# Two residual adds of an 8-core transformer layer move from VectorE to GpSimd

## The chip, the cores and the metric

The kernel runs on all 8 cores of one Trainium2 chip. Each core works alone on its own 1024 of the 8192 tokens; no data goes between cores. The time is the device time of the slowest core, in microseconds (us).

## What is computed

One layer in "sandwich" form: layernorm, attention, layernorm, residual add; then layernorm, feed-forward, layernorm, residual add. Cut to its end, which is what the change touches:

```python
def _layernorm(x, axis=-1, eps=1e-5):
    m = jnp.mean(x, axis=axis, keepdims=True)
    v = jnp.var(x, axis=axis, keepdims=True)
    return (x - m) / jnp.sqrt(v + eps)
...
x = L0_attn_x                                  # (1, 8192, 4096) float32
x = x + _layernorm(_L0_attn_ref(_layernorm(x), wq, wk, wv, wo))
x = x + _layernorm(_L0_ffn_ref(_layernorm(x), W_base, b_base, W_gate, W_thr, b_thr, A_w, B_w))
return x
```

The attention has 32 query heads and 8 key/value heads of 128, with a window of 512 tokens. The feed-forward is a 4096 x 4096 matmul with bias plus a gated sum of 8 rank-16 adapters.

## The kernel before

A core's 1024 tokens are 8 tiles of 128 tokens (`tt` is the tile, `p = tt % 2` its buffer); a tile is a row buffer of 128 partitions x 4096 float32, 2 MB. The program is a chain of blocks, each with one hand-written instruction list per engine. Semaphores carry the order: `c_x.inc(instruction)` raises one when the instruction is done, `wait_ge` and `c_x.wait` hold the engine's list until it has a value. Within a list the order is the program's. The blocks in order:

- Layernorm of the input, key/value projection, query projection with attention, output projection. The last writes its result to `attn_s` in device memory and leaves the statistics of each tile in `bn6a`.
- b4 (lines 634 to 839), a loop over the 8 tiles. SP's list loads `a_row` (the attention result, L660) and `x_row` (the input, L664), waits for the tile's residual add and stores `x1_row` (L668). ScalarE normalizes `a_row` into `lt_row` (L777), of which there is one buffer only. VectorE adds `x_row` and `lt_row` to `x1_row` (L738), takes its statistics (L741, L744), writes the normalized row as bf16 to `x2n_bf` (L748), copies 32 transposed 128x128 pieces out of PSUM into `x2nT` (L754), and does the small steps of the gating of the tile before (`v_gating`). TensorE transposes (L826) and multiplies with the gate and adapter weights `hcat` (L832); it waits for `hcat` before its first transpose. GpSimd's list holds one instruction, the load of `hcat` (L675), a transfer of 4096 short rows. The trace writes both `x1_row` and `x_row` as `x_row`.
- b5 (lines 872 to 961): the 4096 x 4096 matmul, fed by weight loads that GpSimd issues (L885 to L890) after SP has seen everything before finished (`c_bar4`).
- b6 (lines 972 to 1038), again 8 tiles. SP loads `f_row` (L987) when the normalization two tiles earlier is done, then `x1r` (L991), and stores `y_row` of two tiles earlier (L995, for the last two L999), these when the add two tiles earlier is done. VectorE finishes the tile's statistics (L1010, L1012), ScalarE normalizes `f_row` into the single buffer `lt5` (L1036), VectorE adds `x1r` and `lt5` to `y_row` (L1019). The add waits for the load of its `x1r` and for the store of its `y_row` buffer two tiles earlier. GpSimd has no list here.

Of the kernel before, what the change touches and what calls it, by code (L numbers as in the profile page):

```python
# [19 lines left out]
NT_OWN = 8  # L20
# [40 lines left out]
def build_nc(phases=6, dump=False, sub=99, dumpscratch=False):  # L61
# [37 lines left out]
    c_anorm = C("anorm"); c_vadd = C("vadd"); c_ax1d = DmaCtr(nc, "ax1d")  # L99
# [7 lines left out]
    c_anorm5 = C("anorm5"); c_vy = C("vy"); c_ayd = DmaCtr(nc, "ayd")  # L107
# [39 lines left out]
    with (  # L147
# [13 lines left out]
        @b1.sync  # L161
        def _(sy):
            sy.dma_start(iden[:], idend).then_inc(c_ldi.sem, 16)
            sy.dma_start(btr[:], btrd).then_inc(c_ldb.sem, 16)
            for i in range(NT_ALL):
                if i >= 2:
                    sy.wait_ge(c_axn.sem, i - 1)
                c_ldx.inc(sy.dma_start(x_sb[:, i % 2, :],
                                       xs[i * 128:(i + 1) * 128, :]), i)
# [464 lines left out]
    with (  # L634
# [36 lines left out]
        @b4.gpsimd  # L671
        def _(g):
            g.wait_ge(c_twog.sem, 64)
            c_awod.wait_all(g, 64)
            c_ldgh.inc(g.dma_start(  # L675
                hcat[:].rearrange("p (dc j) -> p dc j", dc=32),
                hct.rearrange("dc p j -> p dc j")), 16)

        def v_gating(v, tt):
            hs = hslice(tt)  # L680
# [38 lines left out]
        @b4.vector  # L719
        def _(v):  # L720
            v.wait_ge(c_twog.sem, 64)
            c_awod.wait_all(v, 64)
            for tt in range(NT_OWN):
                p = tt % 2
                v.wait_ge(c_vwos.sem, 56 + tt + 1)
                if tt >= 2:
                    v.wait_ge(c_anorm.sem, tt - 1)
                c_vagg.inc(v.bn_aggr(cols3[:, p, 4:6], bn6a[:, tt, :, :]))
                v.wait_ge(c_ainv3.sem, tt + 1)
                c_vnmi3.inc(v.tensor_scalar(cols3[:, p, 2:3], cols3[:, p, 4:5],  # L730
                                            cols3[:, p, 1:2], -1.0,
                                            ALU.mult, ALU.mult))
                v.wait_ge(c_anorm.sem, tt + 1)
                c_ldxr.wait(v, tt)
                if tt >= 2:
                    v.wait_ge(c_vx2n.sem, tt - 1)
                    c_ax1d.wait(v, tt - 2)
                c_vadd.inc(v.tensor_add(x1_row[:, p, :], x_row[:, p, :], lt_row[:]))  # L738
                v.wait_ge(c_vadd.sem, c_vadd.val)
                for ch in range(8):  # L740
                    c_vbs2.inc(v.bn_stats(bn6b[:, p, ch, :],  # L741
                                          x1_row[:, p, ch * 512:(ch + 1) * 512]))
                v.wait_ge(c_vbs2.sem, c_vbs2.val)
                c_vbnb.inc(v.bn_aggr(bn2b[:, p, 0:2], bn6b[:, p, :, :]))  # L744
                v.wait_ge(c_ainv2.sem, tt + 1)
                if tt >= 1:
                    v.wait_ge(c_tx2t.sem, 8 * tt)
                c_vx2n.inc(v.tensor_scalar(x2n_bf[:], x1_row[:, p, :],  # L748
                                           bn2b[:, p, 0:1], bn2b[:, p, 3:4],
                                           ALU.subtract, ALU.mult))  # L750
                for g in range(8):
                    gi = tt * 8 + g
                    v.wait_ge(c_tx2t.sem, gi + 1)
                    c_vx2e.inc(v.tensor_copy(  # L754
                        x2nT3[:, 4 * g:4 * g + 4, tt * 128:(tt + 1) * 128],
                        ps_t3b[:, gi % 2, :].rearrange("p (c t) -> p c t", c=4)))
                if tt >= 1:
                    v_gating(v, tt - 1)
            v_gating(v, NT_OWN - 1)

        @b4.scalar
        def _(s):
            c_awod.wait_all(s, 64)
            s.wait_ge(c_vini.sem, 2)
            for tt in range(NT_OWN):
                p = tt % 2
                s.wait_ge(c_vagg.sem, tt + 1)
                c_aln3.inc(s.activation(cols3[:, p, 0:1], cols3[:, p, 5:6], AF.Ln,
                                        bias=epsc[:], scale=1.0))
                s.wait_ge(c_aln3.sem, c_aln3.val)  # L770
                c_ainv3.inc(s.activation(cols3[:, p, 1:2], cols3[:, p, 0:1],
                                         AF.Exp, bias=0.0, scale=-0.5))
                s.wait_ge(c_vnmi3.sem, tt + 1)
                c_lda.wait(s, tt)
                if tt >= 2:
                    s.wait_ge(c_vadd.sem, tt - 1)
                c_anorm.inc(s.activation(lt_row[:], a_row[:, p, :], AF.Identity,  # L777
                                         bias=cols3[:, p, 2:3],
                                         scale=cols3[:, p, 1:2]))

                s.wait_ge(c_vbnb.sem, tt + 1)
                c_aln2b.inc(s.activation(bn2b[:, p, 2:3], bn2b[:, p, 1:2], AF.Ln,
                                         bias=epsc[:], scale=1.0))
                s.wait_ge(c_aln2b.sem, c_aln2b.val)
                c_ainv2.inc(s.activation(bn2b[:, p, 3:4], bn2b[:, p, 2:3],
                                         AF.Exp, bias=0.0, scale=-0.5))
                if tt >= 1:
                    ttp = tt - 1
                    hs = hslice(ttp)
                    s.wait_ge(c_vg1.sem, ttp + 1)  # L790
                    s.wait_ge(c_vg3.sem, ttp)
                    s.activation(g8[:], hs[:, 128:136], AF.Exp,
                                 bias=gcols[:, 0:1], scale=1.0,
                                 accum_out=gcols[:, 1:2])
                    c_ag2.inc(s.activation(gcols[:, 3:4], hs[:, 136:137], AF.Exp,
                                           bias=nbtr[:], scale=-1.0), 2)
            ttp = NT_OWN - 1
            hs = hslice(ttp)
            s.wait_ge(c_vg1.sem, ttp + 1)
            s.wait_ge(c_vg3.sem, ttp)  # L800
            s.activation(g8[:], hs[:, 128:136], AF.Exp,
                         bias=gcols[:, 0:1], scale=1.0,
                         accum_out=gcols[:, 1:2])
            c_ag2.inc(s.activation(gcols[:, 3:4], hs[:, 136:137], AF.Exp,
                                   bias=nbtr[:], scale=-1.0), 2)
# [166 lines left out]
    with (  # L972
# [8 lines left out]
        def _(sy):  # L981
# [18 lines left out]
                                       y_row[:, tt % 2, :]), tt)  # L1000
            c_ayd.wait_all(sy, NT_OWN)

        @b6.vector
        def _(v):
            v.wait_ge(c_bar5.sem, 1)
            for tt in range(NT_OWN):
                p = tt % 2
                if tt >= 2:
                    v.wait_ge(c_anorm5.sem, tt - 1)
                c_vagf.inc(v.bn_aggr(cols5[:, p, 4:6], bn6f[:, tt, :, :]))  # L1010
                v.wait_ge(c_ainv5.sem, tt + 1)
                c_vnmi5.inc(v.tensor_scalar(cols5[:, p, 2:3], cols5[:, p, 4:5],  # L1012
                                            cols5[:, p, 1:2], -1.0,
                                            ALU.mult, ALU.mult))
                v.wait_ge(c_anorm5.sem, tt + 1)
                c_ldx1.wait(v, tt)
                if tt >= 2:
                    c_ayd.wait(v, tt - 2)
                c_vy.inc(v.tensor_add(y_row[:, p, :], x1r[:, p, :], lt5[:]))  # L1019

        @b6.scalar
        def _(s):
            s.wait_ge(c_bar5.sem, 1)
            for tt in range(NT_OWN):
                p = tt % 2
                s.wait_ge(c_vagf.sem, tt + 1)
                c_aln5.inc(s.activation(cols5[:, p, 0:1], cols5[:, p, 5:6], AF.Ln,
                                        bias=epsc[:], scale=1.0))
                s.wait_ge(c_aln5.sem, c_aln5.val)
                c_ainv5.inc(s.activation(cols5[:, p, 1:2], cols5[:, p, 0:1],  # L1030
                                         AF.Exp, bias=0.0, scale=-0.5))
                s.wait_ge(c_vnmi5.sem, tt + 1)
                c_ldf.wait(s, tt)
                if tt >= 2:
                    s.wait_ge(c_vy.sem, tt - 1)
                c_anorm5.inc(s.activation(lt5[:], f_row[:, p, :], AF.Identity,  # L1036
                                          bias=cols5[:, p, 2:3],
                                          scale=cols5[:, p, 1:2]))
# [78 lines left out]
```

## Time and profile before

| what | us |
|---|---|
| two runs | 3566.22 and 3597.54, median 3581.88 |
| the profiled execution | 3570.05 |
| its span on the slowest core (core 3) | 3568.5 |
| spans of the eight cores | 3535.0 to 3568.5 |
| busy time, PE | 2497.2 (70%) |
| busy time, DVE (VectorE) | 919.0 (26%) |
| busy time, ACT (ScalarE) | 568.1 (16%) |
| busy time, POOL (GpSimd) | 55.4 (2%), 71 instructions |

The profile names engines as in the table, SP's queue is SPq, and L738 is line 738 of the kernel. Busy times are shares of the whole span; the two blocks that the change touches are b4, about 2583 to 2878 us, and b6, about 3417 us to the end. In "out<-in" a group writes the first name from the second. What stands in square brackets behind an instruction is how long its engine sat idle before it and what ended that.

### The profile page before, as it was taken

How to read it: one execution, taken by the hardware profiler on the slowest of the kernel's cores; microseconds unless marked ns; L12 is line 12 of the kernel's file. 1: busy time of each engine (PE TensorE's matmuls, PEld its weight loads, DVE VectorE, ACT ScalarE, POOL GpSimd, SP SyncE). 2: the span in 40 equal slices, each digit the busy share in tenths (PEclk: the TensorE clock that was granted, in tenths of full speed). 3: DMA queues.
4: the chain of work that ended last, by engine and by line, in shares of the span. 5: the costliest groups of instructions: out<-in, count | busy, mean ns of one | idle time of the engine just before them, and what ended most of it. 6: DMA issues, size and time to landing. Idle time of an engine off the chain costs nothing. (4 is left out here: it accounts for less than half of the span.)

```text
span 3568.5 us, 34860 instructions; the slowest of 8 cores (3535.0 to 3568.5 us)
## 1 busy us (share of the span) xinstructions
PE 2497.2 (70%) x12648; PEld 1221.2 (34%) x12648; DVE 919.0 (26%) x1572; ACT 568.1 (16%) x1107; POOL 55.4 (2%) x71
## 2 busy tenths in 40 slices
PE   2399986777776766777777549999912239999920
PEld 1244433333333333333333324444412114444400
DVE  6700012222223332222222241110146610000012
ACT  2300002222222222222222201000111100000021
POOL 0000000000000000000000000000000000000000
PEclk9999997767666667767767559999955569999965
DMA  6322222111111111111111176567155473555279
GB/s 181 126 44 52 48 43 46 30 30 28 21 27 30 30 30 30 30 30 30 30 30 18 26 136 119 102 114 129 55 190 212 165 124 80 105 108 97 69 225 348
DMA packets 171077, 300.41 MB, mean 84 GB/s; under 512 B 74784, under 2 KB 140320, under 8 KB 156704
## 3 DMA queue, kind: packets, MB, share of 16 engines
q0 software_dynamic: 77104, 120.66, 21.1%
q1 hardware_dynamic: 93808, 177.52, 14.5%
q8 instruction: 107, 1.75, 0.2%
q14 instruction: 58, 0.48, 0.0%
HBM read 343.33 MB, written 75.50 MB: 117 GB/s over the span
## 5 line engine op out<-in xcount | busy, mean ns | idle before, releaser
L434 PE MATMUL ps_q<-xnT_own,wq_bf 128*128 128x512 bf16 x2048 | 502.1, 408 | 44.6 <-ACT qT L492 29.8
L915 PE MATMUL ps_f<-wb_bf,x2nT 128*128 128x512 bf16 x2048 | 456.1, 381 | 46.0 <-DMA wb_bf<-wbt 46.0
L589 PE MATMUL ps_wo<-wo_bf,oT 128*128 128x512 bf16 x2048 | 445.1, 381 | 33.0 <-DMA wo_bf<-wot 33.0
L457 DVE CAST ptT<-ps_pt 128x640 bf16<-128x640 f32 x255 | 210.2, 825 | 998.0 <-PE ps_pt L407 998.0
L407 PE MATMUL ps_pt<-iden,pt 128*128 128x128 bf16 x1280 | 165.1, 287 | 336.6 <-ACT pt L503 336.6
L434 PEld LDWEIGHTS ps_q<-xnT_own,wq_bf 128*128 128x128 bf16 x2048 | 210.6, 105 | 323.7 <-issue 124.9
L589 PEld LDWEIGHTS ps_wo<-wo_bf,oT 128*128 128x128 bf16 x2048 | 201.0, 98 | 276.8 <-issue 37.1
L915 PEld LDWEIGHTS ps_f<-wb_bf,x2nT 128*128 128x128 bf16 x2048 | 195.9, 98 | 289.2 <-issue 64.3
L407 PEld LDWEIGHTS ps_pt<-iden,pt 128*128 128x128 bf16 x1280 | 109.2, 124 | 386.1 <-issue 386.1
L421 PE MATMUL ps_o<-v_sb,ptT 128*128 128x128 bf16 x1280 | 158.7, 279 | 53.9 <-DVE ptT L457 47.8
L283 PE MATMUL ps_kv<-xnT_halo,wkv_bf 128*128 128x512 bf16 x512 | 195.0, 381 | 1.1 <-DVE xnT_own L208 1.1
L286 PE MATMUL ps_kv<-xnT_own,wkv_bf 128*128 128x512 bf16 x512 | 195.0, 381 | 0.0
L289 PE MATMUL ps_kv<-xnT_own,wkv_bf 128*128 128x512 bf16 x512 | 194.9, 381 | 0.0
L950 DVE BATCH_NORM_STATS2 bn6f<-stg 128x6 f32<-128x512 f32 x64 | 44.4, 694 | 488.7 <-ACT stg L939 488.7
L826 PE MATMUL ps_t3b<-iden,x2n_bf 128*128 128x128 bf16 x256 | 36.1, 301 | 185.2 <-DVE x2n_bf L748 131.6
L503 ACT ACTIVATE pt<-ps_sb,scols 128x640 bf16<-128x640 f32 x128 | 101.7, 794 | 372.8 <-DVE scols L465 372.8
L503 ACT ACTIVATE pt<-ps_sa,scols 128x640 bf16<-128x640 f32 x128 | 101.7, 794 | 347.4 <-DVE scols L465 347.4
L620 DVE BATCH_NORM_STATS2 bn6a<-stg 128x6 f32<-128x512 f32 x64 | 44.4, 694 | 434.4 <-ACT stg L603 434.4
L421 PEld LDWEIGHTS ps_o<-v_sb,ptT 128*128 128x128 bf16 x1280 | 106.8, 121 | 110.3 <-issue 103.0
L242 PE MATMUL ps_t<-iden,xn_bf 128*128 128x128 bf16 x384 | 54.2, 302 | 121.2 <-ACT xn_bf L226 88.0
L465 DVE TENSOR_REDUCE scols<-ps_sa 128x1 f32<-128x640 f32 x128 | 105.2, 822 | 54.0 <-PE ps_sa L400 54.0
L465 DVE TENSOR_REDUCE scols<-ps_sb 128x1 f32<-128x640 f32 x128 | 105.3, 823 | 20.2 <-PE ps_sb L400 20.2
(117 smaller groups left out, 1912.1 us busy)
## 6 DMA issues: line engine op xcount, KB each, us to landing
wq_bf<-wqt POOLq DMA_DIRECT2D x32, 1024.0 KB, 8.0
wo_bf<-wot POOLq DMA_DIRECT2D x8, 4096.0 KB, 31.6
wb_bf<-wbt POOLq DMA_DIRECT2D x8, 4096.0 KB, 28.3
x_sb<-xs SPq DMA_DIRECT2D x12, 2048.0 KB, 9.0
attn_s<-stg SPq DMA_DIRECT2D x64, 256.0 KB, 3.0
a_row<-attn_s SPq DMA_DIRECT2D x8, 2048.0 KB, 11.7
x_row<-xs SPq DMA_DIRECT2D x8, 2048.0 KB, 16.7
x_s<-x_row SPq DMA_DIRECT2D x8, 2048.0 KB, 7.1
```

Source lines behind the costliest of these rows:

```text
L242: mi = t.matmul(ps_t[:, gi % 2, q * 128:(q + 1) * 128], xn_bf[:, dc * 128:(dc + 1) * 128], iden[:], start=True, stop=True)
L283: t.matmul(ps_kv[:, j % 2, 0:512], lhs, xnT_halo[:, dc * 512:(dc + 1) * 512], start=(dc == 0), stop=(dc == NDC - 1))
L286: t.matmul(ps_kv[:, j % 2, 512:1024], lhs, xnT_own[:, dc * 1024:dc * 1024 + 512], start=(dc == 0), stop=(dc == NDC - 1))
L289: mi = t.matmul(ps_kv[:, j % 2, 1024:1536], lhs, xnT_own[:, dc * 1024 + 512:(dc + 1) * 1024], start=(dc == 0), stop=(dc == NDC - 1))
L407: mi = t.matmul(ps_pt[:, j * 128:(j + 1) * 128], pt[:, u % 2, j * 128:(j + 1) * 128], iden[:], start=True, stop=True)
L421: mi = t.matmul(pso[:, :], ptT[:, u % 2, j * 128:(j + 1) * 128], v_sb[:, mt * 1024 + kv * 128:mt * 1024 + (kv + 1) * 128], start=(j == 0), ...
L434: mi = t.matmul(ps_q[:, :], wq_bf[:, h % 2, dc * 128:(dc + 1) * 128], xnT_own[:, dc * 1024 + tc * 512:dc * 1024 + (tc + 1) * 512], start=( ...
L457: c_vpte.inc(v.tensor_copy(ptT[:, (u - 1) % 2, :], ps_pt[:]))
L465: c_vnm.inc(v.reduce_max(scols[:, u % 2, 0:1], (ps_sa if u % 2 == 0 else ps_sb)[:, 0:640], axis=AX.X, negate=True))
L503: c_aexp.inc(s.activation(pt[:, u % 2, :], (ps_sa if u % 2 == 0 else ps_sb)[:, 0:640], AF.Exp, bias=scols[:, u % 2, 0:1], scale=1.0, accum ...
L589: mi = t.matmul(ps_wo[:, tt, :], oT3[:, oc, tt * 128:(tt + 1) * 128], wo_bf[:, db % 2, oc * 512:(oc + 1) * 512], start=(oc == 0), stop=(oc ...
L915: t.matmul(ps_f[:, tt, :], x2nT3[:, dc, tt * 128:(tt + 1) * 128], wb_bf[:, ob % 2, dc * 512:(dc + 1) * 512], start=(dc == 0), stop=False)
```

## The change

The residual adds of b4 and of b6 leave VectorE's list and go to GpSimd's, with the waits that they had. The operands, shapes and types are the same. In b4 VectorE now waits for the add of its tile before the statistics; in b6 it waits for nothing of the adds. ScalarE's two normalizations wait for the add of the tile directly before (`tt >= 1`, `tt`) and no longer for that of two tiles before. In b6 GpSimd gets a list of its own.

```diff
--- before.py
+++ after.py
@@ -675,6 +675,14 @@
             c_ldgh.inc(g.dma_start(
                 hcat[:].rearrange("p (dc j) -> p dc j", dc=32),
                 hct.rearrange("dc p j -> p dc j")), 16)
+            for tt in range(NT_OWN):
+                p = tt % 2
+                g.wait_ge(c_anorm.sem, tt + 1)
+                c_ldxr.wait(g, tt)
+                if tt >= 2:
+                    g.wait_ge(c_vx2n.sem, tt - 1)
+                    c_ax1d.wait(g, tt - 2)
+                c_vadd.inc(g.tensor_add(x1_row[:, p, :], x_row[:, p, :], lt_row[:]))
 
         def v_gating(v, tt):
             hs = hslice(tt)
@@ -730,13 +738,7 @@
                 c_vnmi3.inc(v.tensor_scalar(cols3[:, p, 2:3], cols3[:, p, 4:5],
                                             cols3[:, p, 1:2], -1.0,
                                             ALU.mult, ALU.mult))
-                v.wait_ge(c_anorm.sem, tt + 1)
-                c_ldxr.wait(v, tt)
-                if tt >= 2:
-                    v.wait_ge(c_vx2n.sem, tt - 1)
-                    c_ax1d.wait(v, tt - 2)
-                c_vadd.inc(v.tensor_add(x1_row[:, p, :], x_row[:, p, :], lt_row[:]))
-                v.wait_ge(c_vadd.sem, c_vadd.val)
+                v.wait_ge(c_vadd.sem, tt + 1)
                 for ch in range(8):
                     c_vbs2.inc(v.bn_stats(bn6b[:, p, ch, :],
                                           x1_row[:, p, ch * 512:(ch + 1) * 512]))
@@ -772,8 +774,8 @@
                                          AF.Exp, bias=0.0, scale=-0.5))
                 s.wait_ge(c_vnmi3.sem, tt + 1)
                 c_lda.wait(s, tt)
-                if tt >= 2:
-                    s.wait_ge(c_vadd.sem, tt - 1)
+                if tt >= 1:
+                    s.wait_ge(c_vadd.sem, tt)
                 c_anorm.inc(s.activation(lt_row[:], a_row[:, p, :], AF.Identity,
                                          bias=cols3[:, p, 2:3],
                                          scale=cols3[:, p, 1:2]))
@@ -1000,6 +1002,17 @@
                                        y_row[:, tt % 2, :]), tt)
             c_ayd.wait_all(sy, NT_OWN)
 
+        @b6.gpsimd
+        def _(g):
+            g.wait_ge(c_bar5.sem, 1)
+            for tt in range(NT_OWN):
+                p = tt % 2
+                g.wait_ge(c_anorm5.sem, tt + 1)
+                c_ldx1.wait(g, tt)
+                if tt >= 2:
+                    c_ayd.wait(g, tt - 2)
+                c_vy.inc(g.tensor_add(y_row[:, p, :], x1r[:, p, :], lt5[:]))
+
         @b6.vector
         def _(v):
             v.wait_ge(c_bar5.sem, 1)
@@ -1012,11 +1025,7 @@
                 c_vnmi5.inc(v.tensor_scalar(cols5[:, p, 2:3], cols5[:, p, 4:5],
                                             cols5[:, p, 1:2], -1.0,
                                             ALU.mult, ALU.mult))
-                v.wait_ge(c_anorm5.sem, tt + 1)
-                c_ldx1.wait(v, tt)
-                if tt >= 2:
-                    c_ayd.wait(v, tt - 2)
-                c_vy.inc(v.tensor_add(y_row[:, p, :], x1r[:, p, :], lt5[:]))
+
 
         @b6.scalar
         def _(s):
@@ -1031,8 +1040,8 @@
                                          AF.Exp, bias=0.0, scale=-0.5))
                 s.wait_ge(c_vnmi5.sem, tt + 1)
                 c_ldf.wait(s, tt)
-                if tt >= 2:
-                    s.wait_ge(c_vy.sem, tt - 1)
+                if tt >= 1:
+                    s.wait_ge(c_vy.sem, tt)
                 c_anorm5.inc(s.activation(lt5[:], f_row[:, p, :], AF.Identity,
                                           bias=cols5[:, p, 2:3],
                                           scale=cols5[:, p, 1:2]))
```

## Rows read from the trace of the kernel before

**Rows 1.** Cores: microseconds from first to last instruction, mean granted TensorE clock.

```profile
core 3: 3568.5 us, clock 0.787
...
core 5: 3567.1 us, clock 0.788
core 6: 3562.8 us, clock 0.788
```

**Rows 2.** Stretches, microseconds: busy PE, PEld, DVE, ACT, POOL; PEclk, DMA share, GB/s.

```profile
2583.00:2878.00 295.00, 68.88 (x520) 52.34 (x520) 171.66 (x344) 43.73 (x65) 1.67 (x1) 0.53 0.48 175
...
3417.00:3568.50 151.50, 0.00 (x0) 0.00 (x0) 39.08 (x23) 35.67 (x25) 0.00 (x0) 0.50 0.97 332
```

**Rows 3.** Groups by line, 2580 to 2885: busy, mean ns | idle before, releaser.

```profile
L738 DVE TENSOR_TENSOR x_row<-x_row,lt_row 128x4096 f32<-128x4096 f32 x8 | 35.4, 4425 | 43.4 <-ACT lt_row L777 30.6 <-DMA x_row<-xs 12.7
...
L777 ACT ACTIVATE lt_row<-a_row,cols 128x4096 f32<-128x4096 f32 x8 | 30.4, 3801 | 11.3 <-DMA a_row<-attn_s 7.4 <-DVE cols L730 3.9
```

**Rows 4.** Timeline, tile 2 of b4: start, duration, engine, line [idle before <- releaser].

```profile
2667.20 3.80 ACT L777 ACTIVATE lt_row<-a_row,cols 128x4096 f32<-128x4096 f32 x1 [0.52 <-DVE cols L730]
2671.30 4.43 DVE L738 TENSOR_TENSOR x_row<-x_row,lt_row 128x4096 f32<-128x4096 f32 x1 [4.31 <-ACT lt_row L777]
...
2675.83 4.25 DVE L741 BATCH_NORM_STATS2 bn6b<-x_row 128x6 f32<-128x512 f32 x7
```

**Rows 5.** Waits in b4, 2580 to 2885: total, times, longest.

```profile
POOL bT_bf L885 <- SPq L899: 297.5, 1, 297.5
```

**Rows 6.** Timeline, tiles 0 and 1 of b4.

```profile
2583.29 1.67 POOL L675 DMA_DIRECT2D hcat<-hct  x1 [111.63 <-DMA attn_s<-stg]
...
2598.25 4.42 DVE L738 TENSOR_TENSOR x_row<-x_row,lt_row 128x4096 f32<-128x4096 f32 x1 [12.71 <-DMA x_row<-xs]
...
2603.59 0.60 SPq L664 DMA_DIRECT2D x_row<-xs  x1
...
2608.89 2.41 DVE L748 TENSOR_SCALAR x2n_bf<-x_row,bn2b 128x4096 bf16<-128x4096 f32 x1 [0.79 <-ACT bn2b L785]
...
2623.36 1.01 PE L826 MATMUL ps_t3b<-iden,x2n_bf 128*128 128x128 bf16 x8 [43.57 <-DMA hcat<-hct]
...
2635.32 4.42 DVE L738 TENSOR_TENSOR x_row<-x_row,lt_row 128x4096 f32<-128x4096 f32 x1 [4.12 <-ACT lt_row L777]
```

**Rows 7.** Timeline of core 5, tile 0 of b4.

```profile
2612.07 2.41 DVE L748 TENSOR_SCALAR x2n_bf<-x_row,bn2b 128x4096 bf16<-128x4096 f32 x1 [0.79 <-ACT bn2b L785]
...
2620.29 1.01 PE L826 MATMUL ps_t3b<-iden,x2n_bf 128*128 128x128 bf16 x8 [37.74 <-DMA hcat<-hct]
```

**Rows 8.** Timeline of core 6, tile 1 of b4.

```profile
2624.17 4.42 DVE L738 TENSOR_TENSOR x_row<-x_row,lt_row 128x4096 f32<-128x4096 f32 x1 [6.38 <-DMA x_row<-xs]
```

**Rows 9.** DMA queues, 2606 to 2607: packets, MB, share.

```profile
q0 software_dynamic: 400, 0.11, 109.4%
```

**Rows 10.** DMA queues, 2614 to 2618.

```profile
q0 software_dynamic: 22, 0.01, 1.4%
```

**Rows 11.** DMA issues, 2603 to 2624: last number is microseconds to landing.

```profile
x_row<-xs SPq DMA_DIRECT2D x1, 2048.0 KB, 19.4
```

**Rows 12.** Stretches of b6, columns as in rows 2.

```profile
3437.00:3457.00 20.00, 0.00 (x0) 0.00 (x0) 5.94 (x6) 8.24 (x6) 0.00 (x0) 0.50 0.99 320
...
3537.00:3557.00 20.00, 0.00 (x0) 0.00 (x0) 4.92 (x3) 4.53 (x4) 0.00 (x0) 0.50 1.00 426
```

**Rows 13.** Waits of b6, 3405 to 3570.

```profile
DVE y_row L1019 <- DMA y<-y_row: 77.0, 6, 15.0
DVE y_row L1019 <- DMA x1r<-x_s: 21.2, 2, 13.9
```

**Rows 14.** Timeline, last two tiles of b6.

```profile
3542.81 4.43 DVE L1019 TENSOR_TENSOR y_row<-x1r,lt 128x4096 f32<-128x4096 f32 x1 [9.59 <-DMA y<-y_row]
...
3548.73 3.80 ACT L1036 ACTIVATE lt<-f_row,cols 128x4096 f32<-128x4096 f32 x1 [0.52 <-DVE cols L1012]
3557.46 4.42 DVE L1019 TENSOR_TENSOR y_row<-x1r,lt 128x4096 f32<-128x4096 f32 x1 [8.93 <-DMA y<-y_row]
```

## The prediction

> **What bounds the kernel now.** I read the spans of the cores first: the slowest is core 3 with 3568.5 us, core 5 is 1.4 us behind it, core 6 5.7 us [rows 1]. A forecast for the slowest core has to follow all three, since a few microseconds change their order. The table of stretches then shows two blocks of different nature [rows 2]. In b4 (295 us) VectorE is busy 171.7 us, TensorE 68.9, ScalarE 43.7, and the DMA engines are half used: no engine is full, so the block is a chain in which one engine waits for the next. In b6 (151.5 us) the DMA share is 0.97 and VectorE is busy 39.1 us: the block is bound by its transfers. The timeline of one tile of b4 gives the chain's shape [rows 4]: normalization on ScalarE 3.80 us, ends at 2671.00; the add starts at 2671.30, ends at 2675.73; the statistics start at 2675.83. Nothing of VectorE's list lies between the add and its reader, and VectorE idled 4.31 us before the add. So each add of b4 lies whole on the chain. The waits of b6 show the contrary [rows 13]: before its 8 adds VectorE idled 77.0 us for earlier stores and 21.2 us for loads, 12.3 us an add.
>
> **The length of an add on GpSimd.** Each of the 16 adds leaves VectorE, where it takes 4.43 us [rows 3], and comes to an engine whose trace has no such instruction: its longest row in b4 is the 1.67 us DMA issue of L675 [rows 6]. I bound it by the nearest rows. From below: ScalarE passes one operand of this size in 3.80 us [rows 3]; with two operands in step at that pace the add would be 0.6 us shorter than now, and no row excludes that. From above: both fetches and the store one behind the other, each a VectorE pass, 3 x 4.43 = 13.3 us. Between them I take two operands fetched in turn with the store hidden, 2 x 4.43 = 8.86 us, an excess of d = 4.43 us an add. It is the middle, and an estimate: VectorE alone has a row for two operands in one pass.
>
> The Trainium skill speaks against the change here. "GPSIMD Engine Reference", section 3.1, puts a two-input float32 add of 2048 elements a partition at 4497 ns on GpSimd and 2293 ns on VectorE, for the reason that GpSimd has one read port for both inputs; its section 4.1 says to keep elementwise work on VectorE. The trace agrees on VectorE's half: 4.43 us [rows 3] for twice the elements. By the page the add is an estimated 8.99 us, and the sum below would grow by 9 x 0.13 = 1.2 us.
>
> **b4, eight adds.** VectorE's list is unchanged but for the add: it reaches the wait for it right after `vnmi3` and has nothing to do meanwhile. Behind that wait stand the statistics, L748, the copies out of PSUM and the gating, for which TensorE and ScalarE wait. So the whole excess falls on the chain: 8 x 4.43 = +35.4 us. The hand-over: ScalarE to VectorE took 0.30 us in the row shown, the add to its reader on the same engine 0.10 us [rows 4]. I take the first unchanged with GpSimd as receiver and the second as 0.2 us across engines: 8 x 0.1 = +0.8 us. SP's store of `x1_row` and the next tile's two loads start 4.4 us later, as does all that uses them, so they stay hidden. On GpSimd only the weight loads of b5 stand behind the adds, and they wait 297.5 us for SP's barrier [rows 5]: nothing.
>
> **b4, tile 0.** `hcat` is issued at 2583.29 [rows 6]. From 2606 to 2607 its queue moved 400 packets [rows 9], and once the store and the two loads issued after the first add (until 2603.59 [rows 6]) were running it moved 22 packets in 4 us [rows 10]. Its rest crawls behind them; TensorE could begin only at 2623.36, though `x2n_bf` was done at 2611.30 [rows 6], 12.1 us before. With the longer add these three transfers start 4.4 us later; at 400 packets a us the rest is through by then, and TensorE starts when `x2n_bf` is ready. Core 3 gains up to 11.8 us (0.3 us is the normal hand-over). The next limit is `x_row` of tile 1, 19.4 us from issue to landing [rows 11]: it was issued at 2603.59, so with the shift it lands at 2603.6 + 4.4 + 19.4 = 2627.4, and add 1 at 2635.3 + 4.5 - 11.8 = 2628.0 just misses a wait. On core 6, where `hcat` was in time, add 1 had 6.38 us of idle time before it, for `x_row` [rows 8], against 4.31 us where only the normalization ends it [rows 4]: the load cost it 2.1 us. If it costs core 3 as much, the gain is 9.7 us; I take the middle, 10.7. On core 5 TensorE began at 2620.29, `x2n_bf` was done at 2614.48 [rows 7]: it gains 5.8 less 0.2, 5.6 us. Core 6 gains nothing from `hcat`'s landing, but its loads of tile 1 no longer share the DMA engines with the last of it: 0 to 2.1 us, of which I take 2.
>
> **b6.** The DMA share is 0.99 in an early stretch and 1.00 in a late one [rows 12]. A longer add delays the load and the store issued after it by 4.4 us, but the queue holds those of the other buffer meanwhile, and the bytes are the same. An add had 12.3 us of idle time before it on average and 9.6 and 8.9 at the last two [rows 13, 14]; these absorb 4.4. ScalarE's new wait for add `tt - 1` is no new order: before, `vnmi5` of a tile stood behind that add on VectorE. At the end: add 6 starts at 3542.8 and would end at 3551.8, the normalization of tile 7 at 3555.7, still before the store at 3557.4 that add 7 waits for [rows 14]. Then add 7 has no cover, nor has its store: +4.4 and 0.1 for the hand-over, +4.5 us. If the cover of the others is gone, each second add (one buffer's cycle) puts its 4.4 on the path: +13.3 us more.
>
> **Sum.** Common: 35.4 + 0.8 + 4.5 = 40.7 us. Core 3: 3568.5 + 40.7 - 10.7 = 3598.5. Core 5: 3567.1 + 40.7 - 5.6 = 3602.2. Core 6: 3562.8 + 40.7 - 2 = 3601.5. The slowest is core 5; with the 1.6 us by which the execution exceeds its span, 3603.8, rounded to 3604, against 3570.05 of the same execution: +0.95%. That execution lies between the two runs (3566.2 and 3597.5), 12 us under their median; a median of new runs can stand as much above mine.
>
> **Rivals.**
> - A, `hcat` stays late. The crawl on one DMA engine would then be that engine's own, not the other transfers' doing. For it: few packets remained, yet they took 16 us. Against: on core 6 it did not happen. Core 3: 3568.5 + 40.7 + 1.6 = 3611.
> - B, the adds of b6 come into the open, since the queue runs dry when issues come late: 3604 + 13 = 3617. Against: share 0.99 and idle time of 12.3 us.
> - C, GpSimd needs three passes, 13.3 us: 9 x 8.86 + 0.9 = 80.6 us on core 6 less 2: 3562.8 + 78.6 + 1.6 = 3643, +2.05%. It decides for "slower" from an add of about 13.1 us. For it: no row of this engine on such an operand. Against: it needs neither fetch nor store to overlap.
> - D, GpSimd is as fast as VectorE: tile 0 then shifts nothing and `hcat` stays as it is: 3568.5 + 0.9 + 1.6 = 3571. At ScalarE's pace 9 x 0.6 less, 3565. The gains of b6 (VectorE's small steps free of the adds) are hidden behind the transfers.
>
> **How the numbers follow.** The forecast has 0.60, A 0.13, B 0.12, C 0.07, D 0.08. The likeliest gives 3604. The range has to hold A and B and the larger part of what lies between them and the ends: 3578 (an add of some 6 us) to 3645 (C's value); outside lie D and what exceeds C, under 2 in 10. A change of 2%, about 71 us, is what a measurement of this kernel can tell from none: slower 0.08 (C, and a little of B with a slow median), faster 0.02 (D with a favourable median), same 0.90.
>
> **What would show it.** Step by step: L738's successor on POOL near 8.9 us; distance between adds of b4 after tile 1 larger by 4.5 us; TensorE's first L826 right after L748 on every core; in b6 the waits for stores and loads shorter by about the excess while the DMA share stays near 1; GpSimd's last add the final instruction, 4.5 us longer. Wrong would make it: an add outside 6 to 13 us, a POOL add that waits for or slows a transfer, or a DMA share in b6 that falls below 0.95.

## The result, and the profile after

| | before | changed |
|---|---|---|
| median of all runs | 3572.69 us (14 runs) | 3604.36 us (15 runs) |
| lowest run | 3565.32 us | 3600.85 us |
| span of the slowest core, profiled execution | 3568.5 us (core 3) | 3603.0 us (core 4) |

The changed kernel is slower: ratio 1.0089, 95% interval 1.0070 to 1.0108. That is about 32 us, inside 2%. Some runs of either kernel are disturbed and much longer (up to 3864 us); the ratio leaves them out.

The span grew by 34.5 us from core 3 of one execution to core 4 of the other. Where it went, read from the first and last start of each line:

| stretch | these two cores | mean of the eight cores |
|---|---|---|
| start to the first add of b4 | 2598.2 to 2597.9, -0.3 | - |
| first to last add of b4 | 242.4 to 260.3, +17.9 | 235.3 to 260.3, +25.0 |
| to the first load of b6 (last add, last steps of b4, all of b5) | 575.9 to 581.8, +5.8 | 574.6 to 580.3, +5.7 |
| b6 to the end | 152.0 to 163.1, +11.1 | 153.0 to 158.7, +5.7 |

The groups of GpSimd in the changed kernel (line, operation, count | busy us, mean ns | idle before, releaser) give the price that no row of before had:

```profile
L1014 POOL TENSOR_TENSOR y_row<-x1r,lt 128x4096 f32<-128x4096 f32 x8 | 70.4, 8801 | 211.7 <-DMA x1r<-x_s 147.5 <-DMA y<-y_row 64.1
L685 POOL TENSOR_TENSOR x_row<-x_row,lt_row 128x4096 f32<-128x4096 f32 x8 | 70.4, 8801 | 212.2 <-ACT lt_row L779 198.7 <-DMA x_row<-xs 13.6
```

An add of 4096 float32 columns takes 8.80 us on GpSimd, against 4.43 on VectorE [rows 3]: 1.99 times as much, d = 4.38 us. The reader sees the difference of the two blocks in what stands behind the bar: in b4 GpSimd waited for the normalization (seven adds, 198.7 us), in b6 for transfers (of the 147.5 us, 142.4 passed before the first tile of b6, while b5 ran).

One tile of b4 in the timeline, to be held against [rows 4]:

```profile
2663.98 3.80 ACT L779 ACTIVATE lt_row<-a_row,cols 128x4096 f32<-128x4096 f32 x1 [0.53 <-DVE cols L738]
2668.11 8.80 POOL L685 TENSOR_TENSOR x_row<-x_row,lt_row 128x4096 f32<-128x4096 f32 x1 [31.57 <-ACT lt_row L779]
2676.98 0.32 SPq L668 DMA_DIRECT2D x_s<-x_row  x1
2677.01 4.84 DVE L743 BATCH_NORM_STATS2 bn6b<-x_row 128x6 f32<-128x512 f32 x8 [13.23 <-POOL x_row L685]
```

The add starts 0.33 us after the normalization ends and its first reader on VectorE 0.10 us after the add, as it did when both were on VectorE. The chain is the old one with one link longer. Add 1 to add 2 is 2668.11 - 2627.73 = 40.38 us, before 2671.30 - 2635.32 = 35.98: +4.40. Over the six distances from add 1 to add 7 and the eight cores it is +4.3 in the mean (230.5 us against 204.8 together).

The first tile of b4, to be held against [rows 6]:

```profile
2582.68 1.67 POOL L675 DMA_DIRECT2D hcat<-hct  x1 [111.82 <-DMA attn_s<-stg]
...
2597.91 8.80 POOL L685 TENSOR_TENSOR x_row<-x_row,lt_row 128x4096 f32<-128x4096 f32 x1 [13.56 <-DMA x_row<-xs]
...
2607.62 0.92 SPq L664 DMA_DIRECT2D x_row<-xs  x1
...
2612.92 2.41 DVE L750 TENSOR_SCALAR x2n_bf<-x_row,bn2b 128x4096 bf16<-128x4096 f32 x1 [0.79 <-ACT bn2b L787]
...
2615.48 1.01 PE L828 MATMUL ps_t3b<-iden,x2n_bf 128*128 128x128 bf16 x8 [36.49 <-DVE x2n_bf L750]
...
2627.73 8.80 POOL L685 TENSOR_TENSOR x_row<-x_row,lt_row 128x4096 f32<-128x4096 f32 x1 [21.03 <-ACT lt_row L779]
```

TensorE begins 0.15 us after `x2n_bf` is done (2615.33) and no longer waits for `hcat`. How `hcat` landed, us from issue, cores 0 to 7: before 41.8, 24.9, 21.5, 39.8, 21.5, 33.9, 23.6, 22.9; changed 21.4, 21.3, 22.2, 20.8, 21.1, 21.8, 22.0, 21.2. First to last add of b4, same cores: before 246.2, 231.6, 231.1, 242.4, 230.6, 235.3, 232.1, 233.3; changed 260.2 to 260.5 on all.

b6 in stretches (columns as in [rows 12]), its waits, and its last two tiles, to be held against [rows 13, 14]:

```profile
3460.00:3480.00 20.00, 0.00 (x0) 0.00 (x0) 0.49 (x2) 4.63 (x4) 14.36 (x2) 0.50 1.00 318
...
3540.00:3560.00 20.00, 0.00 (x0) 0.00 (x0) 0.49 (x2) 4.19 (x3) 9.17 (x2) 0.50 0.98 310
3560.00:3580.00 20.00, 0.00 (x0) 0.00 (x0) 0.21 (x1) 4.19 (x3) 8.56 (x2) 0.50 1.00 397
3580.00:3603.00 23.00, 0.00 (x0) 0.00 (x0) 0.00 (x0) 3.80 (x1) 10.22 (x2) 0.50 0.60 252
```

```profile
POOL y_row L1014 <- DMA y<-y_row: 64.1, 6, 12.3
```

```profile
3572.62 8.80 POOL L1014 TENSOR_TENSOR y_row<-x1r,lt 128x4096 f32<-128x4096 f32 x1 [11.44 <-DMA y<-y_row]
...
3581.51 3.80 ACT L1045 ACTIVATE lt<-f_row,cols 128x4096 f32<-128x4096 f32 x1 [15.96 <-POOL y_row L1014]
3587.61 8.80 POOL L1014 TENSOR_TENSOR y_row<-x1r,lt 128x4096 f32<-128x4096 f32 x1 [6.19 <-DMA y<-y_row]
```

From 3460 to 3580 the DMA share is 0.98 or more in every stretch of 20 us. GpSimd still idles 10.7 us before an add for the store (64.1 / 6; before 77.0 / 6 = 12.8 [rows 13]); in the mean over the cores 10.5 against 13.4. The last add, 6.19 us of idle before it, has nothing behind it that hides it.

### The profile page after: what moved, and what is told of

It is laid out like the page before. It is cut to its first block and busy times, and to the rows that moved or that the text cites. A ratio compares the mean times of both kernels' runs of the same rounds, so it can differ in the third digit from the quotient of the medians.

```text
span 3603.0 us, 34642 instructions; the slowest of 8 cores (3574.7 to 3603.0 us)
## 1 busy us (share of the span) xinstructions
PE 2468.2 (69%) x12427; PEld 1220.7 (34%) x12648; DVE 848.6 (24%) x1556; ACT 567.1 (16%) x1107; POOL 196.3 (5%) x87
## 5 line engine op out<-in xcount | busy, mean ns | idle before, releaser
L286 PE MATMUL ps_kv<-xnT_own,wkv_bf 128*128 128x512 bf16 x503 | 191.6, 381 | 2.0 <-DVE xnT_own L208 1.4
L289 PE MATMUL ps_kv<-xnT_own,wkv_bf 128*128 128x512 bf16 x501 | 190.6, 380 | 0.5
```

The source lines that it names most:

```text
L286: t.matmul(ps_kv[:, j % 2, 512:1024], lhs, xnT_own[:, dc * 1024:dc * 1024 + 512], start=(dc == 0), stop=(dc == NDC - 1))
L289: mi = t.matmul(ps_kv[:, j % 2, 1024:1536], lhs, xnT_own[:, dc * 1024 + 512:(dc + 1) * 1024], start=(dc == 0), stop=(dc == NDC - 1))
```

## Experiments

Ratios are to the kernel before, timed on the same chip.

**1. The adds of b4 alone.** All of the change to b4, none of that to b6:

```diff
 @b4.gpsimd
+            for tt in range(NT_OWN): ... c_vadd.inc(g.tensor_add(x1_row, x_row, lt_row))
 @b6: as before
```

> The adds of b4 alone move to GpSimd; b6 is as before. Theory: each of the eight adds of b4 lies whole on the chain, so nearly the whole loss is here: from first to last add of b4 260 us on every core (before: 231 to 235 us where hcat was in time), the last add 4.4 us longer, time 25 to 30 us over before, ratio 1.007 to 1.0085. Rival (B of the prediction: the adds of b6 come into the open): b4 would carry only part, 15 to 20 us, ratio 1.004 to 1.0055.

Measured: 1.0069 (1.0051 to 1.0086). First to last add of b4 is 260.0 to 260.4 us on all cores. b6 from its first load to the end took 151.0 to 159.8 us, mean 154.5 (before 149.2 to 157.1, mean 153.0). So b4 carries about four fifths of the loss. That is 25 us, just at the lower end of what was expected. The b6 of this kernel is that of before, so the 1.5 us between its two means is what such a mean moves by itself; over all the runs with b6 as before it lay between 150.9 and 154.8 us.

**2. The adds of b6 alone.**

> The adds of b6 alone move to GpSimd; b4 is as before. Theory: seven of eight adds are covered by the transfers of the other buffer, the last one is not: 4.4 to 6 us over before, ratio 1.001 to 1.0017; first to last add of b6 as before (122 to 133 us over the cores). Rival: one buffer's cycle grows with each add, 13 to 18 us over before, ratio 1.0036 to 1.005, first to last add 13 us longer.

Measured: 1.0015 (1.0003 to 1.0027), 5 us. b6 took 158.5 us in the mean over the cores: 5.5 us over before, the same as in the changed kernel (158.7). First to last add of b6 is 122.7 to 130.3 us over the cores, 126.7 in the mean, as before. The interval holds the theory's 4.4 to 6 us and excludes the rival's 13. The two parts add up: 1.0069 + 0.0015 - 1 = 1.0084 against 1.0089.

**3. Was the late `hcat` the other transfers' doing?**

```diff
                 sy.wait_ge(c_vadd.sem, tt + 1)
+                if tt == 0:
+                    sy.wait_ge(c_ldgh.sem, 16)
                 c_ax1d.inc(sy.dma_start(x1_s[...], x1_row[...]), tt)
```

> The kernel before, with one wait more: after the first add of b4 SP waits until hcat has landed, before it issues the store and the two loads. Theory: the last packets of hcat crawl only because these three transfers run beside them; hcat then lands within about 6 us of the add's end, TensorE starts its first transposes 0.3 us after x2n_bf on all eight cores, and no core has the 10 us gap; the time is 0 to 8 us under before. Rival A: the crawl is the queue's own; SP then waits some 20 us on the late cores, x_row of tile 1 comes that much later, and the time is 5 to 15 us over before.

Measured: 0.9988 (0.9977 to 0.9998), about 4 us faster. The timeline of its slowest core:

```profile
2583.38 1.67 POOL L677 DMA_DIRECT2D hcat<-hct  x1 [112.00 <-DMA attn_s<-stg]
...
2599.80 4.43 DVE L740 TENSOR_TENSOR x_row<-x_row,lt_row 128x4096 f32<-128x4096 f32 x1 [14.16 <-DMA x_row<-xs]
...
2606.60 0.32 SPq L670 DMA_DIRECT2D x_s<-x_row  x1
...
2610.44 2.41 DVE L750 TENSOR_SCALAR x2n_bf<-x_row,bn2b 128x4096 bf16<-128x4096 f32 x1 [0.79 <-ACT bn2b L787]
...
2612.99 1.01 PE L828 MATMUL ps_t3b<-iden,x2n_bf 128*128 128x128 bf16 x8 [33.48 <-DVE x2n_bf L750]
```

SP had to wait only 2.4 us after the add (2604.2 to 2606.6); `hcat` landed 23.1 us after its issue, and TensorE began 0.16 us after `x2n_bf` (2612.85). On all eight cores the first transposes start 2.5 to 2.6 us after the start of L750, that is without a wait. With the three transfers held back for 2.4 us, the gap that was 12.1 us long on core 3 is gone: they were the cause. Rival A falls. Holding them back has a price of its own: from add 0 to add 1 this core took 29.99 us, 7.1 less than core 3 of before but still 3.8 more than core 4 of before (26.20), where `hcat` was in time and nothing was held.

**4. The add divided between the two engines.** In b4, VectorE columns 0 to 2687, GpSimd 2688 to 4095:

```diff
-c_vadd.inc(v.tensor_add(x1_row[:, p, :], x_row[:, p, :], lt_row[:]))
+c_vadd.inc(v.tensor_add(x1_row[:, p, 0:2688], x_row[:, p, 0:2688], lt_row[:, 0:2688]))   # VectorE
+c_gadd.inc(g.tensor_add(x1_row[:, p, 2688:4096], ...))                                  # GpSimd
```

> In b4 each add is divided: VectorE adds columns 0 to 2687, GpSimd columns 2688 to 4095, both released by the same normalization; b6 is as before. Alone they would take 2.9 us (2688/4096 of 4.43) and 3.0 us (1408/4096 of 8.80). If the engines do not get in each other's way, both end about 3.1 us after the normalization, 1.3 us a tile sooner than before: 10 us under before. Rival: one of them waits for the other, the pair takes 5.9 us, 1.5 us a tile longer: 12 us over before. The Trainium skill, SBUF - State Buffer, says that a VectorE instruction with two SBUF inputs and a GpSimd instruction that reads SBUF contend for a shared port, the second blocked until the first ends; by that the rival holds.

Measured: 1.0015 (1.0004 to 1.0027). Timeline of one tile:

```profile
2665.51 2.96 DVE L750 TENSOR_TENSOR x_row<-x_row,lt_row 128x2688 f32<-128x2688 f32 x1 [4.37 <-ACT lt_row L793]
2665.52 5.95 POOL L687 TENSOR_TENSOR x_row<-x_row,lt_row 128x1408 f32<-128x1408 f32 x1 [31.63 <-ACT lt_row L793]
...
2671.57 4.84 DVE L756 BATCH_NORM_STATS2 bn6b<-x_row 128x6 f32<-128x512 f32 x8 [3.11 <-POOL x_row L687]
```

Both start at once. VectorE needs its 2.96 us; GpSimd's 1408 columns are recorded with 5.95 us, of which 2.95 pass until VectorE ends and 3.00 behind it, about what 1408 columns take alone (3.0 by length). They ran one after the other and a tile's sum took 5.95 us against 4.43 undivided. First to last add became 240.7 to 242.3 us, 241.4 in the mean, about 10 us more than the 231.7 (mean) of the cores with `hcat` in time, which is the rival's 7 x 1.5; the time rose by only 5 us since the later store and loads of tile 0 let `hcat` through here too (it landed after 19.8 to 24.6 us on all cores). The Trainium skill ("SBUF — State Buffer", section "Who interferes with whom") says that two such instructions want the same pair of SBUF ports and that the first to issue has it for its whole length, while the other stands still. The trace agrees: VectorE lost nothing (2.96 us against 2.90 by length), GpSimd 2.95 us. In b4 of the changed kernel this could not be seen, because VectorE stands still while GpSimd adds.

**5 and 6. The add taken off the chain.** If an add costs its full length only because it lies on the chain, it must cost nothing beside it. Two versions of b4 begin the next tile early, with the add on GpSimd (e5) and on VectorE after the copies out of PSUM (e6); b6 as before:

```diff
 VectorE: statistics(tt)
+         first statistics step of tt+1 (v_agg)
          x2n_bf(tt)
+         v_nmi(tt+1)
          copies(tt)
+         add(tt+1)                 # e6 only; in e5 on GpSimd
          v_gating(tt-1)
 ScalarE: second scale(tt)
+         normalize(tt+1)
 SP:      +loads(tt+1) before the wait for add(tt)
```

> Only b4 is changed against the kernel before, in two ways: the adds are on GpSimd, and the next tile is begun early. VectorE does the next tile's first statistics step before x2n_bf of this one and its vnmi3 right after, ScalarE normalizes the next tile right after this one's second scale, and SP issues the next tile's two loads before it waits for this tile's add. Theory: the excess of 4.4 us costs only because the add lies on the chain. Here normalization (3.8) and add (8.8) run beside VectorE's copies and gating, which last longer; the distance between adds falls from 33.9 us (before) by normalization, add and the small steps around them, 10 us less the 0.6 that stay, to about 24.5 us, and the time by about 7 x 9.4 = 66 us: ratio 0.981 to 0.984. Rival: VectorE and GpSimd get in each other's way. The gating's small VectorE instructions read SBUF through the port that the split add showed to be held (GpSimd's 1408 columns took 5.92 us, 2.96 of it waiting), and stand still until the add ends: up to 5 us a tile, distance 28 to 29.5 us, ratio about 0.99.

> The same early beginning of the next tile, but with the add on VectorE (4.43 us), placed after the tile's copies out of PSUM. Theory: the add stays in VectorE's list, the only engine without idle time left; distance between adds 24.5 + 4.5 = 29 us, time 7 x 4.9 = 34 us under before, ratio 0.989 to 0.992, so it loses 31 us to the version with the adds on GpSimd. Rival (the engines get in each other's way): the two come out within 10 us of each other.

Measured: e5 0.9946 (0.9932 to 0.9960), e6 0.9904 (0.9890 to 0.9917). e6 came out as expected in time, but by two errors against each other; e5 missed (0.981 to 0.984 expected) and is some 15 us slower than e6, where the theory had it 31 us faster and the rival within 10; tile 0 makes that difference, as shown below. First the distance between adds. e5, the add of 2702.31 and what VectorE did beside it:

```profile
2702.31 8.82 POOL L689 TENSOR_TENSOR x_row<-x_row,lt_row 128x4096 f32<-128x4096 f32 x1 [17.05 <-ACT lt_row L800]
...
2706.66 0.15 DVE L705 TENSOR_SCALAR gcols<-gcols 128x1 f32<-128x1 f32 x1
2706.92 4.23 DVE L706 TENSOR_SCALAR g<-g,gcols 128x8 f32<-128x8 f32 x1
...
2711.26 0.17 DVE L708 TENSOR_SCALAR g<-g 128x8 f32<-128x8 f32 x1
...
2728.25 8.81 POOL L689 TENSOR_TENSOR x_row<-x_row,lt_row 128x4096 f32<-128x4096 f32 x1 [17.12 <-ACT lt_row L800]
```

The distance is 25.94 us, down from 33.9 (tiles 2 to 7 of before, mean) and near the 24.5 expected, so an add of 8.8 us does hide. But L706, which takes 290 ns in the kernel before (there L694), is recorded with 4.23 us and ends at 2711.15, 0.02 us after GpSimd's add (2711.13). It is a small instruction, 128 x 8 float32, both sides in SBUF; its neighbour L705 of 128 x 1 ran in its usual 0.15 us beside the same add. Over the eight tiles:

```profile
L706 DVE TENSOR_SCALAR g<-g,gcols 128x8 f32<-128x8 f32 x8 | 15.1, 1891 | 0.9
```

That is 1891 ns in the mean against 290, some 13 us of VectorE. A reader must not take it for work: the wait stands inside the recorded duration. It came in every second tile (4.23, 4.58, 4.30 us). In the tiles between, VectorE idled 3.9 to 4.1 us before L699 for TensorE's L856, since their gating shares a PSUM bank with the tile in hand, and L706 then came late enough to wait for 0.1 to 0.4 us only. And e6, with the add on VectorE:

```profile
2690.20 4.42 DVE L749 TENSOR_TENSOR x_row<-x_row,lt_row 128x4096 f32<-128x4096 f32 x1
...
2690.44 3.70 PE L861 MATMUL ps_h<-hcat,x2nT 128*128 128x137 bf16 x32 [0.94 <-DVE x2nT L776]
2694.54 0.16 DVE L691 TENSOR_REDUCE gcols<-ps_h 128x1 f32<-128x8 f32 x1
...
2716.20 4.42 DVE L749 TENSOR_TENSOR x_row<-x_row,lt_row 128x4096 f32<-128x4096 f32 x1
```

Its distance is 26.00 us, not 29. The add always runs beside TensorE's L861 (3.7 us). In every second tile VectorE's next step needs that result, so it would have idled there as it does in e5; in the others the add's 4.42 us stand where e5 has the wait behind GpSimd. So GpSimd's advantage, which I had put at 31 us, was nil in the steady part. The expected time of e6 was met only because a loss in tile 0 came against it.

Both lost time in tile 0. In e5:

```profile
2614.40 2.41 DVE L765 TENSOR_SCALAR x2n_bf<-x_row,bn2b 128x4096 bf16<-128x4096 f32 x1 [0.56 <-ACT bn2b L822]
...
2656.93 1.01 PE L850 MATMUL ps_t3b<-iden,x2n_bf 128*128 128x128 bf16 x8 [77.63 <-DMA hcat<-hct]
```

TensorE waited until 2656.93 for `hcat`, 40 us after `x2n_bf` (24 us in e6); `hcat` landed after 73.8 us (e5) and 53.6 us (e6). The early loads of tile 1, with the store and the loads of tile 2 behind them, had kept the other queue busy. How much that costs stands in the packet counts of e5, here from 2604 to 2608 us (packets, MB, share; q1 is the queue of SP's transfers, q0 that of `hcat`):

```profile
q1 hardware_dynamic: 108, 1.52, 111.2%
q0 software_dynamic: 108, 0.03, 7.1%
```

While both have work they move packet for packet (79 and 78 from 2592 to 2596, 110 and 111 from 2624 to 2628), but one of SP's packets carries about 14 KB and one of `hcat`'s 0.27 KB. From 2632 to 2636, when SP's queue had little to move (43 packets), `hcat` moved 1047.

**7. A longer add in b6.** Where does the cover end? Before each add GpSimd adds half of the columns once more:

```diff
+c_vy0.inc(g.tensor_add(y_row[:, p, 0:2048], x1r[:, p, 0:2048], lt5[:, 0:2048]))
+g.wait_ge(c_vy0.sem, tt + 1)
 c_vy.inc(g.tensor_add(y_row[:, p, :], x1r[:, p, :], lt5[:]))
```

> As e2_b6_only, but in b6 GpSimd adds half of the columns once more before each add (the result is the same), so that a tile's add takes 8.8 + 4.4 + 0.1 = 13.3 us, what rival C of the prediction named. Theory: seven of eight adds are still covered (the idle time before an add was 10.8 to 12.3 us in b6 of the changed kernel, 6.2 at the last), normalization and add together take 17.3 us of a 20 us tile; the time is 4.4 to 6 us over e2_b6_only, 9 to 12 over before: ratio 1.0025 to 1.0033. Rival B: each second add comes into the open, 18 us or more over e2_b6_only, ratio 1.006 or more.

Measured: 1.0039 (1.0025 to 1.0054). b6 took 163.1 us in the mean over the cores, 4.6 over experiment 2: again one excess, the last add's. The time of the slowest core was up by more, 8.6 us over experiment 2 and 14 over before: above the 9 to 12 expected, though the interval reaches down to 9, and under the rival's 18 over experiment 2 (1.006 or more), which it excludes. The profiled execution has one core far above the others, with 170.3 us in b6 and `hcat` late as well; whether that is the rest of the excess no run shows. The waits of GpSimd in b6 on that core:

```profile
POOL y_row L1012 <- DMA y<-y_row: 21.3, 3, 8.0
POOL y_row L1012 <- ACT lt L1046: 16.6, 4, 4.2
```

The cover is used up here: only three adds still waited for a store, up to 8.0 us, and four for the normalization, 4.2 us each, which is its own length. Normalization and add together now take 17.6 us from tile to tile where neither waits for a store (3553.27 to 3570.87), and the pace of the transfers is about 18 us a tile (126.7 / 7 before).

**8 and 9. Both findings together.** e6 and e5 with the wait of experiment 3.

> e6_pipe_dve with one wait more: after the first add of b4 SP waits for hcat before it issues the store and the loads of tile 2. In e6 these and the early loads of tile 1 kept hcat back: TensorE began at 2637.95, 24 us after x2n_bf was ready. Theory: hcat is then through within 10 us of the first add, and all of the 24 us but 2 to 5 come back: 20 us under e6, ratio 0.983 to 0.986 to before. Rival: hcat's packets are slow for another reason; then nothing or less than 5 us is gained.

> e5_pipe_pool with the same wait. In e5 TensorE began its first tile at 2656.93, 40 us after x2n_bf. Theory: 36 us under e5; the distance between adds of later tiles is 26 us in both, with the add on GpSimd (e5) as on VectorE (e6), so against e8 only the first add's 4.4 us are lost, and the tile-0 start: 3 to 8 us over e8, ratio 0.985 to 0.987 to before. Rival (an add on GpSimd pays once it is off the chain): under e8 by 10 us or more.

Measured: e8 0.9857 (0.9842 to 0.9873), e9 0.9855 (0.9834 to 0.9876): 51 us faster than the kernel before, 83 us faster than the changed one, and equal to each other. Both gained most of what `hcat` had cost: e8 is 17 us under e6 where TensorE's wait fell by 19, e9 32 us under e5 where it fell by 38. Where the first transposes began (start of `x2n_bf`, then of TensorE), first e8, then e9:

```profile
2612.64 2.41 DVE L770 TENSOR_SCALAR x2n_bf<-x_row,bn2b 128x4096 bf16<-128x4096 f32 x1 [0.56 <-ACT bn2b L829]
...
2620.66 1.01 PE L857 MATMUL ps_t3b<-iden,x2n_bf 128*128 128x128 bf16 x8 [39.56 <-DMA hcat<-hct]
```

```profile
2613.57 2.41 DVE L767 TENSOR_SCALAR x2n_bf<-x_row,bn2b 128x4096 bf16<-128x4096 f32 x1 [0.56 <-ACT bn2b L824]
...
2617.66 1.01 PE L852 MATMUL ps_t3b<-iden,x2n_bf 128*128 128x128 bf16 x8 [38.59 <-DMA hcat<-hct]
```

In e8 TensorE still waited 5.6 us for `hcat` (2615.05 to 2620.66), in e9 1.7 us (2615.98 to 2617.66); over the cores 4.9 to 8.6 and 1.7 to 4.7. The longer first add is paid back by a shorter wait, which is why e9 is not the 3 to 8 us behind that I had expected.

**10. The wait for the port taken away.** e9 with the gating values in PSUM for L706 to L717 (there L709 to L719), so that the instruction that waited no longer reads and writes its tile in SBUF:

```diff
-step(v.tensor_scalar(g8[:], g8[:], gcols[:, 2:3], gcols[:, 6:7], ALU.mult, ALU.add))
+step(v.tensor_scalar(g8p[:, 0:8], g8p[:, 0:8], gcols[:, 2:3], gcols[:, 6:7], ALU.mult, ALU.add))   # g8p is in PSUM
...
-step(v.tensor_add(gcols[:, 1:2], gcols[:, 7:8], gcols[:, 0:1]))
+step(v.tensor_scalar(gcols[:, 1:2], gcols[:, 7:8], gcols[:, 0:1], None, ALU.add))
```

> e9_pipe_pool_hcat, but the 128 x 8 gating values lie in PSUM instead of SBUF for the steps L706 to L717, and the one sum of two SBUF columns takes its second column as a scalar; no VectorE instruction beside GpSimd's add then has two ports' worth of SBUF operands. In e5 L706 stood 4.2 to 4.6 us in every second tile until GpSimd's add ended, and in the other tiles VectorE idled 3.9 to 4.1 us for TensorE. Theory: only the first of these goes away; the distance between adds alternates between about 26 and 22 us, three tiles of the steady part gain 4.2 us, 10 to 13 us under e9, ratio 0.9815 to 0.983, and only now is an add on GpSimd faster than one on VectorE (e8). Rival: the 4.2 us are not a wait for the port, or come back elsewhere; then e10 equals e9 within 3 us.

> e8_pipe_dve_hcat once more, beside e10 on the same chip: ratio 0.985 to 0.987, distance between adds 26 us; 10 us over e10 by the theory, equal to it by the rival.

Measured: 0.9810 (0.9787 to 0.9834), and e8 beside it 0.9852 (0.9833 to 0.9872); the profiled executions took 3507.6 us and, e8, 3520.1. The ratio of e10 rests on two runs only, 3507.64 and 3507.95 us; that of e8 on four, 3520.1 to 3525.7, so that the two do not overlap. The adds of b4 in e10 and the small instruction:

```profile
2646.55 8.81 POOL L692 TENSOR_TENSOR x_row<-x_row,lt_row 128x4096 f32<-128x4096 f32 x1 [13.15 <-ACT lt_row L804]
2672.15 8.82 POOL L692 TENSOR_TENSOR x_row<-x_row,lt_row 128x4096 f32<-128x4096 f32 x1 [16.79 <-ACT lt_row L804]
2694.20 8.82 POOL L692 TENSOR_TENSOR x_row<-x_row,lt_row 128x4096 f32<-128x4096 f32 x1 [13.24 <-ACT lt_row L804]
2720.04 8.81 POOL L692 TENSOR_TENSOR x_row<-x_row,lt_row 128x4096 f32<-128x4096 f32 x1 [17.02 <-ACT lt_row L804]
2741.99 8.81 POOL L692 TENSOR_TENSOR x_row<-x_row,lt_row 128x4096 f32<-128x4096 f32 x1 [13.14 <-ACT lt_row L804]
```

```profile
2676.76 0.29 DVE L709 TENSOR_SCALAR g8p<-g8p,gcols 128x8 f32<-128x8 f32 x1
```

The distances alternate, 25.60, 22.05, 25.84, 21.95 us, and 25.83 to the last; first to last add is 165.0 us on this core against 173.7 in e9 (8.7 less) and 177.1 in the slowest core of the e8 beside it. The third wait of e9 stood behind the start of the last add, and that stretch, to the first load of b6, is 3.8 us shorter (584.3 to 580.5 in the mean). L709, the former L706, takes 0.29 us beside GpSimd's add (2672.15 to 2680.97); over all cores no such instruction beside an add took over 0.30. So the 4.2 us were the wait behind GpSimd's add, and with it gone the add is better on GpSimd than on VectorE, by 12 us (profiled executions) to 15 us (ratios). No run has the gating values in PSUM and the add on VectorE; there is little to gain there, since in e8 the same instruction takes 0.29 us with its values in SBUF and the other gating steps differ by less than 0.06 us. This is the fastest version: about 68 us under the kernel before.

## Why the prediction was right

It said 3604 us against 3570.05, an increase of 34 us; measured were 3604.36 against 3572.69 in the median, an increase of 32. The sum was right in its terms, with small errors on both sides. That the two times agree within 0.4 us is luck: the increase was 2 us too large and the execution it started from 2.6 us under the median.

- *Length of an add*: 8.86 us taken, 8.80 measured. The estimate was two passes at VectorE's pace, chosen as the middle between 3.80 and 13.3. The reason given with it, two operands fetched in turn, was not tested by any run. The figure of the Trainium skill ("GPSIMD Engine Reference", section 3.1), doubled, is an estimate of 8.99 us, 0.19 over what was measured.
- *b4, each add whole on the chain*: 7 distances x 4.43 + 0.7, less 2, was +29.7 for a core with `hcat` in time; measured 260.3 against 230.6 to 233.3 (231.7 in the mean), +28.6. The hand-over was sized 0.1 us too high: GpSimd to VectorE takes 0.10 us like VectorE to itself. A distance grew by 4.3 us where 4.5 was said. Experiment 1 confirms the share.
- *Tile 0*: TensorE starts right behind `x2n_bf` on all cores, as predicted; experiment 3 shows the cause. On core 3 the gain was sized 10.7 us; comparing add 0 to add 1, 37.07 us before plus 4.38 against 29.82 in the changed kernel, it is 11.6. On core 5 it is by the same sum 5.4, on core 0, which the prediction left out, 15.4. Without this the change would have cost that much more on the cores where `hcat` was late.
- *The last add of b4*: in the sum as the eighth, 4.5 us; the stretch with it and all of b5 grew 5.7 us in the mean. Of this 4.6 lie between the last add and the first weight load of b5 (41.7 to 46.4 us), as said. The other 1.1 lie in the wait of TensorE for the weights, which the sum had at nothing (40.6 to 41.7 us, and 41.7 in experiment 1; 40.1 to 41.2 in experiments 2, 3 and 7); why, no run shows.
- *b6*: +4.5 predicted, +5.7 in the mean over cores of one execution each, +5.5 in experiment 2, 5 us by its timed ratio. Last add to end of span 11.0 us on the slowest core before, 15.4 in the changed kernel, +4.4, is the term itself; the remaining 1 us is less than the mean of an unchanged b6 moves from run to run (150.9 to 154.8 us), and no run separates it. The idle time before an add for a store was to shrink by about the excess; it shrank by 2.9 us in the mean (13.4 to 10.5), and first to last add grew by 1.9 (126.7 to 128.6), which experiment 2 does not show (126.7).
- *Which core decides*: I had core 5, 3602.2, with 3598.5 and 3601.5 beside it. It was core 4, 3603.0, which was among the quick ones before. Which core is last changes from execution to execution (core 4 was at 3541.7 before); the sum stood because it was made for several, and because the core that was last began b4 within 0.3 us of the same time in both executions, which no term of it had.
- *Rivals*: A (crawl of its own) falls by experiment 3, B (b6 uncovered) by 2 and 7, C and D by the row of 8.80 us.

## What to carry to other kernels

Before work moves to another engine, look at what the first engine does in the meantime: if its next instruction waits for that work, nothing is unloaded and the full difference in length is paid, here 4.3 us for each tile of b4. What gains is a different order, not a different engine: beginning the next tile's load, normalization and add early, and keeping a load of many short rows from running beside large ones, gave 1.4% with the add on either engine. GpSimd became the better place, 1.9%, only when the add was off the chain and nothing on VectorE stood waiting behind it. An instruction that looks long in a trace may be a short one that waits inside its recorded time; compare with the same line where the other engine is idle.

## What the runs showed of the hardware

- A load of many short rows (4096 packets, from GpSimd's queue) nearly stops while large packets from SP's queue are in flight: 400 packets a us at first [rows 9], 22 in 4 us beside them [rows 10], and in e5 one of its 0.27 KB packets for each 14 KB packet of the other queue (108 and 108). It landed 20.8 to 22.2 us from issue in the changed kernel, where the three transfers came behind it, 33.9 to 41.8 us on the three late cores of before, and 71 to 74 us in e5, where tile 1 was loaded early as well. Holding SP back for 2.4 us brought it to 19.4 to 24.9 us (experiment 3).
- VectorE and GpSimd block each other for whole instructions: GpSimd's [128 x 1408] add waited 2.95 us behind VectorE's of [128 x 2688], and VectorE's 128 x 8 instruction with both sides in SBUF waited behind GpSimd's add (0.29 us becoming 4.23), while instructions of 128 x 1 (0.15 us), copies out of PSUM (0.68 us) and the same 128 x 8 instruction on a PSUM tile (0.29 us) take as long beside an add as without one.
- GpSimd's add takes 4.49 us for 2048 columns (experiment 7) and 8.80 us for 4096, 2.1 ns a column.
